# Hop stage of a graph transformer: the first two periods as lists of their own, and two MLP chunks moved behind the first scores

## The chip, the cores and the metric

The kernel runs on one core of a Trainium2 chip (trn2). The metric is the device time of one execution in microseconds, as the median of several runs. A profile is one further execution, recorded by the hardware profiler. The engines are PE (TensorE: matmuls, and PEld for its weight loads), DVE (VectorE), ACT (ScalarE), POOL (GpSimd) and SP (which issues DMAs here). Each works through its own list of instructions in order, and they wait for each other on semaphores.

## The reference

64 graphs of 128 nodes with 256 features go through two layers, each with 8 heads of 32.

```python
# layer 0: attention with an adjacency bias, then an MLP
nx = _ln(x, ln1_g, ln1_b)
scores = einsum(q, k) / sqrt(HD) + where(adj > 0, 0.1 * adj * adj, -inf)
x1 = x + (softmax(scores) @ v) @ wo + bo
x  = x1 + gelu(_ln(x1, ln2_g, ln2_b) @ w1 + b1) @ w2 + b2
# layer 1: masked attention, applied four times
scores = where(adj == 0, -16384.0, einsum(q, k))
pros = softmax(scores); z = z_init = v
for _ in range(4):
    z = 0.9 * (pros @ z) + 0.1 * z_init
out = layernorm(x + z) * gamma + beta
```

## The kernel before

The graphs are taken in 16 groups of four (`GROUPS`, `G`), each as two pairs. Three phases follow each other: attention of layer 0, its MLP, and layer 1, called the hop stage. Between them the activations of all groups stay in SBUF (`acts`). Products with weights are made in float32r, three matmuls for each (high by high, low by high, high by low part).

**MLP** (lines 1000 to 1140). A group has eight chunks of hidden features (`MC`). For each chunk PE makes an up product (`mlp_up`, line 182), ACT the gelu (line 1101), DVE splits it into a high and a low part (`split_hidden`, lines 1121 and 1123), and PE makes the down product (`down_chunk`, line 1071), which accumulates in banks 6 and 7. Down chunks follow two chunks behind the up chunks. The hidden buffers form a ring of four. In the last group PE transposes group 0 of the hop stage (`hop_transpose`, line 214) ahead of the last two down chunks, 6 and 7. Then `mlp_add_down` on DVE (line 191) adds the sum to `acts`.

**Hop stage** (from line 1142). For a group, PE makes eight chunks `project(g, 0..7)`: 0 and 1 are the transposes of the input (line 214), 2 and 3 are q, 4 and 5 are k (line 221), 6 and 7 are v of either pair (line 230). They use two PSUM banks in turn (`lin`), so a chunk waits until the one two before has been copied out: 0 and 1 wait for `z0_ready` of the group before, which DVE's `values` (line 1768) gives. ACT copies the high half of the transposes (line 1616), DVE makes the low half (`split_low_half`, line 200), and q waits for both (`lo_ready`). `scores(g, pair)` (line 243) fills four banks. For each of eight rounds (slots) DVE multiplies with `keep` (`keep_round`, line 1779) and adds the mask with a running minimum (`mask_round`, line 1793); ACT makes the exponentials (line 1638), DVE inverts their sums (`invert_sums`, line 1805), POOL multiplies (`normalise_round`, line 1302). Then PE transposes the probabilities in eight units (`transpose_probs`, line 1420), ACT copies them (line 1649), and four hops follow for each pair: `forward` (line 1429), ACT's `copy_hop` (line 1654), `back` (line 1439), DVE's `take_hop` (line 1819). The normalisation of the result ends a group. POOL also makes `keep` and `fill` of a group from the adjacency (`mask`, lines 1274 and 1277), 0.1 of the values (`z_parts`, line 1285) and the residual (line 1294). SP loads the adjacency of group g + 2 when `mask_ready` counts mask(g).

The order on each engine is written out by hand. One body, `for t in PERIODS`, stands for a period in which groups t + 1, t and t - 1 are worked on at once; it runs from t = -2, and conditions such as `if 0 <= t - 1 < GROUPS` leave out groups that do not exist. The loop is unrolled when the program is built. The last period and the end are lists of their own. So the first periods, t = -1 to 1, hold the same steps in the same order as the later ones, with those left out that have no group yet. `mlp_add_down` of the last group stands ahead of DVE's loop, and `mask(t)` of period t stands between normalising rounds 4 and 5 of the group before.

Of the kernel before, what the change touches and what calls it, by code (L numbers as in the profile page):

```python
# [10 lines left out]
B, N, F = 64, 128, 256  # L11
H = 8
# [3 lines left out]
GROUPS = B // G  # L16
# [4 lines left out]
PAIR = 2  # L21
# [20 lines left out]
def graph_transformer(nc, x, adj, vec_cols, vec_rows, wq, wk, wv, wo, w1, w2, hwq, hwk, hwv, out):  # L42
# [23 lines left out]
    with outer:  # L66
# [74 lines left out]
        h_hi_ready = sem("xsT_hi_ready")  # L141
        h_lo_ready = sem("xsT_lo_ready")
        tr = bank[4:6]

        def mlp_norm_stats(dve, g):
            for j in range(G):
# [854 lines left out]
        def mlp_phase():  # L1001
            s = ExitStack()
            with s:
# [153 lines left out]
        def hop_phase():  # L1157
            s = ExitStack()
            with s:
                xsT = xnT  # L1160
                z0_part = [sb(s, f"z0_part{i}", [128, G, F]) for i in range(2)]
                resid = [sb(s, f"resid{i}", [128, G, F]) for i in range(2)]
                probs = [sb(s, f"h_probs{i}", [128, PAIR, H, N]) for i in range(2)]
                least = [sb(s, f"h_least{i}", [128, PAIR * H]) for i in range(2)]
                sums = [sb(s, f"h_sums{i}", [128, PAIR, KH]) for i in range(2)]
                shares = [sb(s, f"shares{i}", [128, PAIR, KH]) for i in range(2)]
# [63 lines left out]

                PERIODS = range(-2, GROUPS - 1)
                last = GROUPS - 1


# [31 lines left out]
                def _(pool):  # L1268
# [45 lines left out]
                    def root_one(j):  # L1314
# [4 lines left out]
                        pool.wait_ge(one_var[j], 1)  # L1319
                        nc.gpsimd.tensor_tensor(rstd[:, n:n + 1], var_eps[:, n:n + 1], neg_half[:, n:n + 1], ALU.pow)\  # L1320
                            .then_inc(one_rstd[j], 1)

                    for t in PERIODS:
                        if 0 <= t - 1 < GROUPS:
# [57 lines left out]
                def _(pe):  # L1382
# [95 lines left out]
                    def back_one(hop, j):  # L1478
                        pe.wait_ge(one_copied[j], hop + 1)
                        for half in range(KH):  # L1480
                            transpose = nc.tensor.transpose(one_bank[j][:, half * 128:(half + 1) * 128],  # L1481
                                                            zT[1][:, j, half * N:(half + 1) * N], ident[:, :])
                        transpose.then_inc(one_back[j], 1)

                    for t in PERIODS:
                        if 0 <= t - 1 < GROUPS:
# [125 lines left out]
                def _(act):  # L1612
# [44 lines left out]
                    def copy_one(hop, j):  # L1657
                        act.wait_ge(one_fwd[j], hop + 1)
                        nc.scalar.activation(zT[1][:, j, :], one_bank[j][:, 0:F], ACT.Copy, scale=1.0 - ALPHA)\
                            .then_inc(one_copied[j], 1)  # L1660

                    for t in PERIODS:
                        if 0 <= t - 2 < GROUPS:
# [98 lines left out]
                def _(dve):  # L1762
# [114 lines left out]
                    def scale_one(j):  # L1877
# [194 lines left out]
```

## Time and profile before

| | us |
|---|---|
| median of 3 runs | 1219.44 (1218.2 to 1221.09) |
| the profiled execution | 1218.69 |
| its span | 1216.9 |
| PE busy | 1184.4 (97%) |
| DVE busy | 1002.6 (82%) |
| ACT busy | 817.3 (67%) |
| POOL busy | 638.8 (52%) |

Attention takes the span up to about 375 us, the MLP up to about 760 us, the hop stage the rest. Times in rows are counted from the start of the span. A row of an engine in order of time gives start, length, line, operation, output and input, how many instructions were merged, and in brackets how long the engine was idle before and what ended that. Lengths of matmuls overlap, since they are pipelined; the distance between two starts is what a block costs.

### The profile page before, as it was taken

To read this page: it belongs to the slowest core of one execution; us is meant where nothing else is said; L and a number is where in the kernel's file an instruction comes from. 1 tells how busy PE (TensorE), PEld (TensorE's weight loads), DVE (VectorE), ACT (ScalarE), POOL (GpSimd) and SP (SyncE) were. 2 spreads that over 40 slices of the span, in tenths; PEclk is the share of its full clock that TensorE was granted. 3 is DMA by queue.
4 is the path that set the end of the run, shared out by engine and by line. 5 is a ranking of instruction groups with operands and counts; after the bars stand their busy time and mean duration, and the time that the engine had idled before them with its cause. 6 is when DMAs were issued, how large, how long until landed. Compare 5 with 4: busy or idle time off the path is not lost. (4 is left out here: it accounts for less than half of the span.)

```text
span 1216.9 us, 36975 instructions
## 1 busy us (share of the span) xinstructions
PE 1184.4 (97%) x13418; PEld 1029.2 (85%) x13418; DVE 1002.6 (82%) x3878; ACT 817.3 (67%) x2791; POOL 638.8 (52%) x553
## 2 busy tenths in 40 slices
PE   9999999999997999999999999899999999999986
PEld 8788888888876999999999999688888888888875
DVE  7899989898874867766776775589999999999997
ACT  3799898998994223222222222689899899888984
POOL 6778878778763211211121120366776666667673
PEclk9899999999999999999999999899999999999999
DMA  5110110100001000000000000000010011000001
GB/s 184 47 54 28 35 46 28 54 28 28 27 2 45 1 1 0 0 0 0 0 0 0 0 0 9 10 11 29 29 37 29 28 42 33 29 29 28 29 20 46
DMA packets 15324, 31.79 MB, mean 26 GB/s; under 512 B 1600, under 2 KB 4672, under 8 KB 15168
## 3 DMA queue, kind: packets, MB, share of 16 engines
q1 hardware_dynamic: 12480, 25.96, 6.4%
q10 hardware_dynamic: 2688, 3.81, 0.9%
q8 instruction: 90, 1.47, 0.5%
q14 instruction: 66, 0.54, 0.1%
HBM read 21.38 MB, written 8.39 MB: 24 GB/s over the span
## 5 line engine op out<-in xcount | busy, mean ns | idle before, releaser
L1101 ACT ACTIVATE hid<-bank,b_folded 128x512 f32<-128x512 f32 x128 | 88.3, 691 | 252.5 <-PE bank L182 252.5
L1302 POOL TENSOR_TENSOR h_probs<-h_probs,shares 128x512 f32<-128x512 f32 x128 | 132.8, 1043 | 168.3 <-DVE shares L1805 168.1
L684 ACT ACTIVATE probs<-probs,least 128x128 f32<-128x128 f32 x512 | 198.5, 397 | 13.8 <-DVE least L786 11.3
L1638 ACT ACTIVATE h_probs<-h_probs,h_least 128x128 f32<-128x128 f32 x512 | 198.4, 398 | 3.5 <-DVE h_least L1793 3.2
L393 POOL TENSOR_TENSOR probs<-probs,a_shares 128x512 f32<-128x512 f32 x128 | 131.6, 1042 | 74.2 <-DVE a_shares L813 71.9
L1071 PE MATMUL bank<-w_hi,hid_hi 128*128 128x256 f32 x512 | 146.4, 286 | 1.8 <-DVE hid_lo L1123 1.8
L1121 DVE CAST hid_hi<-hid 128x512 fp32r<-128x512 f32 x128 | 85.0, 664 | 73.7 <-ACT hid L1101 73.7
L1071 PE MATMUL bank<-w_hi,hid_lo 128*128 128x256 f32 x512 | 145.6, 284 | 0.0
L1071 PE MATMUL bank<-w_lo,hid_hi 128*128 128x256 f32 x512 | 145.4, 284 | 0.0
L156 POOL TENSOR_SCALAR var_eps<-moments 128x4 f32<-128x4 f32 x16 | 3.7, 229 | 240.9 <-DVE moments L151 240.9
L1793 DVE CUSTOM_DVE_ANT_0 h_probs<-bank,fill 128x128 f32<-128x128 f32 x512 | 117.5, 285 | 9.8 <-DVE bank L1779 3.5
L1429 PE MATMUL bank<-h_probsT,z 128*32 128x128 f32 x3968 | 122.4, 274 | 1.9 <-DVE z L1819 1.9
L786 DVE CUSTOM_DVE_ANT_0 probs<-bank,bias 128x128 f32<-128x128 f32 x512 | 116.3, 284 | 9.5 <-PE bank L243 4.8
L1429 PEld LDWEIGHTS bank<-h_probsT,z 128*32 128x32 f32 x3968 | 104.2, 110 | 12.1 <-issue 4.9
L1071 PEld LDWEIGHTS bank<-w_hi,hid_hi 128*128 128x128 f32 x512 | 98.5, 192 | 6.1 <-DVE hid_lo L1123 2.0
L1071 PEld LDWEIGHTS bank<-w_lo,hid_hi 128*128 128x128 f32 x512 | 98.5, 192 | 3.7
L1638 ACT ACTIVATION_READ_ACCUMULATOR h_probs<-h_probs,h_least 128x1 f32 x512 | 101.6, 198 | 0.0
L182 PE MATMUL bank<-xnT_hi,w_hi 128*128 128x512 f32 x256 | 101.1, 395 | 0.0
L182 PE MATMUL bank<-xnT_hi,w_lo 128*128 128x512 f32 x256 | 100.8, 394 | 0.0
L684 ACT ACTIVATION_READ_ACCUMULATOR probs<-probs,least 128x1 f32 x512 | 100.6, 196 | 0.0
L182 PE MATMUL bank<-xnT_lo,w_hi 128*128 128x512 f32 x256 | 99.6, 389 | 0.0
L1071 PEld LDWEIGHTS bank<-w_hi,hid_lo 128*128 128x128 f32 x512 | 98.5, 192 | 0.0
(154 smaller groups left out, 3527.2 us busy)
## 6 DMA issues: line engine op xcount, KB each, us to landing
xin<-x_in SPq DMA_DIRECT2D x16, 512.0 KB, 3.6
out<-y SPq DMA_DIRECT2D x31, 256.0 KB, 2.1
adj_sb<-adj_in SPq DMA_DIRECT2D x16, 256.0 KB, 3.9
h_adj_sb<-adj_in SPq DMA_DIRECT2D x16, 256.0 KB, 3.1
acts<-w ACTq DMA_DIRECT2D x2, 1024.0 KB, 11.1
rows<-vec_rows ACTq DMA_DIRECT2D x1, 640.0 KB, 6.4
acts<-wq ACTq DMA_DIRECT2D x1, 256.0 KB, 4.7
acts<-wk ACTq DMA_DIRECT2D x1, 256.0 KB, 5.0
```

The lines of the kernel that those rows point to most:

```text
L156: nc.gpsimd.tensor_scalar(var_eps[:, :], moments[:, :, 1], EPS, None, ALU.add)\
L182: last = nc.tensor.matmul(bank[m % RING][:, :], w[:, k, m * 128:(m + 1) * 128], a[:, k, :], start=(n == 0), stop=(n == len(todo) - 1))
L393: nc.gpsimd.tensor_tensor(part, part, shares[slot % 2][:, :, :].unsqueeze(3) .broadcast_to([128, PAIR, KH, N]), ALU.mult).then_inc(normali ...
L684: last = nc.scalar.activation(probs[pair][:, j, h, :], probs[pair][:, j, h, :], ACT.Exp, scale=-1.0, bias=least[pair][:, j, h:h + 1], accu ...
L786: last = nc.vector.tensor_tensor_reduce(out=probs[pair][:, j, h, :], in0=score_bank[r][:, (2 * j + half) * N:(2 * j + half + 1) * N], in1= ...
L1071: last = nc.tensor.matmul(acc[j // 2][:, (j % 2) * F:(j % 2 + 1) * F], a[:, j * N:(j + 1) * N], w[:, m, :], start=(m == 0 and n == 0 and j ...
L1101: nc.scalar.activation(hid[m % RING][:, :], bank[m % RING][:, :], ACT.Gelu, bias=b1_folded[:, m:m + 1]).then_inc(gelu_done, 1)
L1121: nc.vector.tensor_copy(hid_hi[r][:, :], hid[r][:, :]).then_inc(hid_hi_ready, 1)
L1302: nc.gpsimd.tensor_tensor(part, part, shares[slot % 2][:, :, :].unsqueeze(3) .broadcast_to([128, PAIR, KH, N]), ALU.mult).then_inc(normali ...
L1429: product = nc.tensor.matmul(to[D * c:D * (c + 1), (2 * j + half) * N:(2 * j + half + 1) * N], z_[:, j, h * D:(h + 1) * D], probsT[pair][: ...
L1638: last = nc.scalar.activation(probs[pair][:, j, h, :], probs[pair][:, j, h, :], ACT.Exp, scale=-1.0, bias=least[pair][:, j * H + h:j * H + ...
L1793: last = nc.vector.tensor_tensor_reduce(out=probs[pair][:, j, h, :], in0=score_bank[r][:, q * N:(q + 1) * N], in1=fill[g % 2][:, PAIR * pa ...
```

## The change

The periods up to t = 1 are taken out of the loop, which now begins at t = 2, and their steps are written as one list on PE, ACT, DVE and POOL, in another order. On PE, `down_chunk` of the last MLP group is kept in a dictionary so that the hop stage can call it: chunks 6 and 7 come after `scores(0, 0)`, and chunks 4 and 5 after the hop transposes. On DVE `mlp_add_down` comes behind `invert_sums(0, 5)`. On POOL `mask(1)` comes right behind `mask(0)`. Since the last two down chunks read the MLP's weights and hidden parts while the hop stage already runs, one buffer of probabilities (`h_probs0`) gets memory at the end, the other the place of the first, and a tile that nothing uses (`under_w2`) fills the gap. Apart from that nothing changes in what is computed, or in how many instructions compute it.

```diff
@@ MLP, PE @@
-                            if m >= 2:
+                            if m >= 2 and (nxt or m < MC - 2):
                                 down_chunk(g, m - 2, early=not prev)
...
-                        for m in (MC - 2, MC - 1):
+                        for m in ((MC - 2, MC - 1) if nxt else (MC - 4, MC - 3)):
                             down_chunk(g, m, early=False)
 
                     run(pe, group)
+                    mlp_end["down_chunk"] = down_chunk
@@ hop stage, memory @@
-                probs = [sb(s, f"h_probs{i}", [128, PAIR, H, N]) for i in range(2)]
+                probs_behind = sb(s, "h_probs1", [128, PAIR, H, N])
+                sb(s, "under_w2", [128, PAIR, H, N])
...
+                probs = [sb(s, "h_probs0", [128, PAIR, H, N]), probs_behind]
...
-                PERIODS = range(-2, GROUPS - 1)
+                PERIODS = range(2, GROUPS - 1)
@@ POOL @@
+                    mask(0)
+                    mask(1)
+                    normalise_round(0, 0)
...
+                    normalise_round(0, 5)
+                    z_parts(0)
+                    normalise_round(0, 6)
+                    normalise_round(0, 7)
+                    normalise_round(1, 0)
@@ PE @@
+                    down_chunk = mlp_end["down_chunk"]
+                    project(0, 2)
+                    project(0, 3)
+                    project(0, 4)
+                    project(0, 5)
+                    scores(0, 0)
+                    project(0, 6)
+                    down_chunk(GROUPS - 1, MC - 2, early=False)
+                    project(0, 7)
+                    project(1, 0)
+                    project(1, 1)
+                    down_chunk(GROUPS - 1, MC - 1, early=False)
+                    scores(0, 1)
+                    project(1, 2)
+                    project(1, 3)
+                    transpose_probs(0, 0)
+                    project(1, 4)
+                    transpose_probs(0, 1)
+                    transpose_probs(0, 2)
+                    project(1, 5)
+                    transpose_probs(0, 3)
+                    project(1, 6)
+                    scores(1, 0)
+                    forward(0, 0, 0)
+                    project(1, 7)
+                    back(0, 0, 0)
+                    project(2, 0)
+                    project(2, 1)
+                    transpose_probs(0, 4)
+                    forward(0, 0, 1)
+                    transpose_probs(0, 5)
+                    project(2, 2)
...
+                    project(2, 7)
+                    back(0, 1, 1)
+                    scores(2, 0)
+                    forward(1, 0, 0)
+                    forward(0, 1, 2)
@@ ACT @@
+                    project(0, 2)
+                    project(0, 3)
+                    project(0, 4)
+                    project(0, 5)
+                    exponentials(0, 0)
+                    exponentials(0, 1)
+                    project(1, 0)
+                    project(1, 1)
+                    exponentials(0, 2)
+                    exponentials(0, 3)
+                    project(1, 2)
+                    exponentials(0, 4)
+                    project(1, 3)
+                    copy_probs(0, 0)
+                    exponentials(0, 5)
...
@@ DVE @@
+                    keep_round(0, 0)
+                    keep_round(0, 1)
+                    mask_round(0, 0)
+                    keep_round(0, 2)
+                    mask_round(0, 1)
+                    values(0, 0)
+                    keep_round(0, 3)
+                    values(0, 1)
+                    mask_round(0, 2)
+                    invert_sums(0, 0)
+                    mask_round(0, 3)
+                    split_low_half(dve, 1, 0, hi_ready, lo_ready)
+                    invert_sums(0, 1)
+                    split_low_half(dve, 1, 1, hi_ready, lo_ready)
+                    invert_sums(0, 2)
+                    keep_round(0, 4)
+                    mask_round(0, 4)
+                    invert_sums(0, 3)
...
+                    mask_round(0, 7)
+                    invert_sums(0, 5)
                     mlp_add_down(dve, GROUPS - 1)
+                    values(1, 0)
...
```

## Rows read from the trace of the kernel before

**Rows 1.** The page, part 1: busy time and share of the span, by engine.

```profile
PE 1184.4 (97%) x13418; PEld 1029.2 (85%) x13418; DVE 1002.6 (82%) x3878; ACT 817.3 (67%) x2791; POOL 638.8 (52%) x553
```

**Rows 2.** Short windows: length, each engine's busy us and count, granted clock (PEclk), DMA.

```profile
765.00:770.00 5.00, 4.41 (x59) 3.92 (x57) 2.94 (x11) 2.48 (x5) 0.00 (x0) 1.00 0.01 3
...
770.00:775.00 5.00, 1.78 (x6) 1.32 (x7) 4.18 (x20) 3.55 (x16) 0.58 (x1) 0.68 0.00 0
...
785.00:790.00 5.00, 3.88 (x55) 3.27 (x53) 2.77 (x19) 5.00 (x19) 4.41 (x4) 1.00 0.09 18
...
790.00:795.00 5.00, 4.08 (x65) 3.56 (x60) 4.42 (x22) 4.34 (x20) 2.08 (x2) 1.00 0.11 40
```

**Rows 3.** The same view, one period's length later in the hop stage.

```profile
847.00:874.00 27.00, 27.00 (x443) 23.80 (x441) 26.08 (x110) 24.35 (x87) 18.33 (x17) 1.00 0.10 32
```

**Rows 4.** PE in order of time: start, length, operation, count, idle before and releaser.

```profile
768.81 0.60 PE L214 MATMUL bank<-ident,acts 128*128 128x128 f32 x4
...
771.80 1.09 PE L214 MATMUL bank<-ident,acts 128*128 128x128 f32 x4 [2.39 <-DVE z L1768]
...
774.30 0.79 PE L221 MATMUL bank<-xnT_hi,wq_hi 128*128 128x512 f32 x1 [1.41 <-DVE xnT_lo L200]
...
784.17 1.09 PE L1420 MATMUL bank<-ident,h_probs 128*128 128x128 f32 x8 [0.80 <-POOL h_probs L1302]
```

**Rows 5.** The same view: first instructions of blocks around the change of stages.

```profile
756.24 0.37 PE L1071 MATMUL bank<-w_hi,hid_hi 128*128 128x256 f32 x1
...
759.19 0.40 PE L221 MATMUL bank<-xnT_hi,wq_hi 128*128 128x512 f32 x1
...
764.66 0.28 PE L230 MATMUL bank<-wv_hi,xnT_hi 128*128 128x256 f32 x1
...
766.18 1.17 PE L243 MATMUL bank<-h_kT,h_qT 32*128 32x128 f32 x32
...
779.25 1.17 PE L243 MATMUL bank<-h_kT,h_qT 32*128 32x128 f32 x32
```

**Rows 6.** ACT in order of time, the same stretch.

```profile
754.21 0.69 ACT L1101 ACTIVATE hid<-bank,b_folded 128x512 f32<-128x512 f32 x1 [2.13 <-PE bank L182]
...
764.86 0.69 ACT L1627 ACTIVATE h_kT<-bank,cols 128x512 f32<-128x512 f32 x1 [0.67 <-PE bank L221]
...
765.56 1.28 ACT L1638 ACT_TABLE_LOAD   x1
```

**Rows 7.** DVE in order of time, the same stretch.

```profile
755.40 0.69 DVE L1123 TENSOR_TENSOR hid_lo<-hid,hid_hi 128x512 fp32r<-128x512 f32 x1
...
756.72 1.29 DVE L200 TENSOR_TENSOR xnT_lo<-bank,xnT_hi 128x512 fp32r<-128x512 f32 x2 [0.63 <-ACT xnT_hi L1108]
...
768.38 0.29 DVE L1793 CUSTOM_DVE_ANT_0 h_probs<-bank,fill 128x128 f32<-128x128 f32 x1 [0.19 <-DVE bank L1779]
...
769.23 0.70 DVE L1779 TENSOR_TENSOR bank<-bank,keep 128x512 f32<-128x512 f32 x1
```

**Rows 8.** POOL in order of time, from the last MLP groups on.

```profile
728.10 2.02 POOL L1274 TENSOR_SCALAR fill<-h_adj_sb 128x512 f32<-128x512 int32 x1
...
774.42 1.04 POOL L1302 TENSOR_TENSOR h_probs<-h_probs,shares 128x512 f32<-128x512 f32 x1 [43.48 <-DVE shares L1805]
```

**Rows 9.** DVE in order of time, beside POOL's work in the MLP.

```profile
725.91 2.39 DVE L1121 CAST hid_hi<-hid 128x512 fp32r<-128x512 f32 x1 [0.37 <-ACT hid L1101]
...
729.23 0.41 DVE L1121 CAST hid_hi<-hid 128x512 fp32r<-128x512 f32 x1
```

**Rows 10.** PE in order of time, two waits where attention gives way to the MLP.

```profile
374.81 1.53 PE L479 MATMUL bank<-ident,probs 128*128 128x128 f32 x12 [1.44 <-POOL probs L393]
...
388.81 0.39 PE L1071 MATMUL bank<-w_hi,hid_hi 128*128 128x256 f32 x1 [1.84 <-DVE hid_lo L1123]
```

**Rows 11.** Short windows, one behind either of these two waits.

```profile
375.00:376.00 1.00, 1.00 (x11) 1.00 (x11) 0.00 (x1) 0.49 (x2) 1.00 (x1) 1.00 0.00 0
...
389.00:390.00 1.00, 1.00 (x8) 1.00 (x8) 0.96 (x3) 0.00 (x0) 0.00 (x0) 0.75 0.78 259
```

More of the change, by code:

```diff
@@ L143, in graph_transformer @@
         tr = bank[4:6]
+        mlp_end = {}
         def mlp_norm_stats(dve, g):
@@ L1321, in root_one @@
                             .then_inc(one_rstd[j], 1)
+                    mask(0)
+                    mask(1)
+                    normalise_round(0, 0)
+                    normalise_round(0, 1)
+                    normalise_round(0, 2)
+                    normalise_round(0, 3)
+                    normalise_round(0, 4)
+                    normalise_round(0, 5)
[3 more added lines that the diff above has]
+                    normalise_round(1, 0)
                     for t in PERIODS:
@@ L1483, in back_one @@
                         transpose.then_inc(one_back[j], 1)
+                    down_chunk = mlp_end["down_chunk"]
[30 more added lines that the diff above has]
+                    project(2, 2)
+                    back(0, 0, 1)
+                    transpose_probs(0, 6)
+                    project(2, 3)
+                    transpose_probs(0, 7)
+                    forward(0, 0, 2)
+                    forward(0, 1, 0)
+                    scores(1, 1)
+                    project(2, 4)
+                    back(0, 1, 0)
+                    project(2, 5)
+                    back(0, 0, 2)
+                    transpose_probs(1, 0)
+                    forward(0, 1, 1)
+                    forward(0, 0, 3)
+                    transpose_probs(1, 1)
+                    project(2, 6)
+                    transpose_probs(1, 2)
+                    back(0, 0, 3)
+                    transpose_probs(1, 3)
+                    project(2, 7)
[3 more added lines that the diff above has]
+                    forward(0, 1, 2)
                     for t in PERIODS:
@@ L1660, in copy_one @@
                             .then_inc(one_copied[j], 1)
+                    project(0, 2)
[13 more added lines that the diff above has]
+                    exponentials(0, 5)
+                    copy_probs(0, 1)
+                    project(1, 4)
+                    copy_probs(0, 2)
+                    project(1, 5)
+                    copy_probs(0, 3)
+                    exponentials(0, 6)
+                    exponentials(0, 7)
+                    copy_hop(0, 0, 0)
+                    exponentials(1, 0)
+                    project(2, 0)
+                    project(2, 1)
+                    exponentials(1, 1)
+                    copy_hop(0, 0, 1)
+                    copy_probs(0, 4)
+                    copy_probs(0, 5)
+                    exponentials(1, 2)
+                    copy_probs(0, 6)
+                    copy_probs(0, 7)
+                    project(2, 2)
+                    exponentials(1, 3)
+                    project(2, 3)
+                    copy_hop(0, 1, 0)
+                    project(2, 4)
+                    copy_hop(0, 0, 2)
+                    exponentials(1, 4)
+                    exponentials(1, 5)
+                    copy_probs(1, 0)
+                    project(2, 5)
+                    copy_hop(0, 0, 3)
+                    copy_probs(1, 1)
+                    copy_hop(0, 1, 1)
+                    copy_probs(1, 2)
+                    copy_probs(1, 3)
+                    exponentials(1, 6)
+                    exponentials(1, 7)
+                    copy_hop(1, 0, 0)
+                    copy_hop(0, 1, 2)
+                    exponentials(2, 0)
+                    project(3, 0)
+                    project(3, 1)
+                    exponentials(2, 1)
+                    copy_hop(1, 0, 1)
+                    copy_probs(1, 4)
                     for t in PERIODS:
@@ new lines, in _ @@
+                    mask_round(0, 3)
[6 more added lines that the diff above has]
+                    invert_sums(0, 3)
+                    keep_round(0, 5)
+                    keep_round(0, 6)
+                    mask_round(0, 5)
+                    mask_round(0, 6)
@@ new lines, in _ @@
+                    keep_round(0, 7)
+                    invert_sums(0, 4)
+                    mask_round(0, 7)
+                    invert_sums(0, 5)
+                    mlp_add_down(dve, GROUPS - 1)
+                    values(1, 0)
+                    keep_round(1, 0)
+                    invert_sums(0, 6)
+                    mask_round(1, 0)
+                    keep_round(1, 1)
+                    invert_sums(0, 7)
+                    values(1, 1)
+                    take_hop(0, 0, 0)
@@ new lines, in _ @@
+                    mask_round(1, 1)
+                    split_low_half(dve, 2, 0, hi_ready, lo_ready)
+                    split_low_half(dve, 2, 1, hi_ready, lo_ready)
+                    invert_sums(1, 0)
+                    keep_round(1, 2)
+                    invert_sums(1, 1)
+                    mask_round(1, 2)
+                    keep_round(1, 3)
+                    mask_round(1, 3)
+                    take_hop(0, 0, 1)
+                    invert_sums(1, 2)
+                    keep_round(1, 4)
@@ new lines, in _ @@
+                    keep_round(1, 5)
+                    invert_sums(1, 3)
+                    mask_round(1, 4)
+                    take_hop(0, 1, 0)
+                    mask_round(1, 5)
+                    take_hop(0, 0, 2)
+                    invert_sums(1, 4)
+                    keep_round(1, 6)
+                    keep_round(1, 7)
+                    mask_round(1, 6)
+                    mask_round(1, 7)
+                    values(2, 0)
+                    invert_sums(1, 5)
+                    take_hop(0, 0, 3)
@@ new lines, in _ @@
+                    final_stats(0, 0)
+                    values(2, 1)
+                    take_hop(0, 1, 1)
+                    keep_round(2, 0)
+                    invert_sums(1, 6)
+                    keep_round(2, 1)
+                    mask_round(2, 0)
+                    invert_sums(1, 7)
+                    mask_round(2, 1)
+                    take_hop(1, 0, 0)
+                    keep_round(2, 2)
+                    take_hop(0, 1, 2)
+                    split_low_half(dve, 3, 0, hi_ready, lo_ready)
@@ L1884, in _ @@
+                    invert_sums(2, 0)
+                    split_low_half(dve, 3, 1, hi_ready, lo_ready)
                     for t in PERIODS:
```

## The prediction

> **What bounds the kernel now.** The page comes first: matmuls fill 97% of the span [rows 1], so what is to be had lies in a few places. One of them is the change from the MLP to the hop stage, so the second view is the table of short windows over it [rows 2]. Read PE's busy time against the window's length and the granted clock beside it. From 765 to 795 us PE stands idle for 0.59 + 3.22 + 1.12 + 0.92 us in four of the windows and 0.80 us ahead of 784.17 [rows 2, 4], together 6.65, and in one window the clock is 0.68. Everywhere else PE is the engine to feed: in a later period of the hop stage it is busy 27.00 of 27 us, with DVE at 26.08, ACT at 24.35 and POOL at 18.33 [rows 3]. So a microsecond of PE that is saved in the change of stages should reach the end, as nothing behind it stands still on PE. The third view is PE in order of time, with what ended each idle stretch [rows 4]: the transposes of group 1 (line 214) wait 2.39 us for values (DVE line 1768), the first projection of group 1 waits 1.41 us for the low half of its input, and the first probabilities are waited for 0.80 us behind POOL. These are all one pattern: group 0 has been projected, group 1 has not, and PE has nothing in its list but the next link of one chain.
>
> **What the old order costs: 6.65 + 2.7.** The idle time is 6.65 us. The slow clock costs more on top. The projections q of group 1 run from 774.30 to 779.25, 4.95 us for 12 matmuls; the four q and k blocks of group 0 ran at full clock from 759.19 to 764.66, 5.47 us for 24, so 2.73 for 12 [rows 4, 5]. That is 2.22 us. The four transposes at 771.80 took 1.09 us where the four before took 0.60 [rows 4], another 0.49. Together 9.35 us, which is the most that filling this place can give.
>
> **What the change does with it.** (1) The last two down chunks of the MLP, 756.24 to 759.19, are 2.95 us of PE work [rows 5] that needs nothing from the hop stage. They move behind the first scores and behind the transposes of group 1, where PE waited. They add no work. Their wait (for the split of the hidden chunk) has long been met there, and what is queued behind it on PE loses nothing. Who waits for them is mlp_add_down, which moves on DVE behind the reciprocal of round 5; its only reader in this stretch is the first forward product of group 0, which stands behind three more projection blocks and two scores in the new list. Two DVE instructions of the common size (two such take 1.29, so 0.60 apart [rows 7]) fall where DVE waits for PE anyway. I cost them at nothing; without that cover it would be 1.2 us.
>
> (2) With chunks 4 and 5 now behind the hop transposes, up chunk 7 follows up chunk 6 at once. The low half for the first projection must be ready 0.8 (transposes) plus 2.9 (two chunks) = 3.7 us after up chunk 7. Before that come gelu of chunk 7 (0.69, and about 0.2 to start [rows 6]), its split (a cast of 0.41 and a difference of 0.69) and two low halves (1.29) [rows 7, 9]: 3.3 us, 3.4 with what lies between. Slack 0.3, cost 0; bounds 0 to 0.5.
>
> (3) mask(1) leaves the middle of POOL's normalising rounds and stands right behind mask(0), at about 731 us, where POOL sleeps for 43 us afterwards [rows 8]. mask_ready then comes earlier, and with it SP's load of the adjacency of group 3; its buffer is free, and SP has nothing else due, so the earlier transfer costs nothing. On the other side, mask(1) now runs beside DVE's splits of the MLP. The mask's first half takes 2.02 us [rows 8], and during it a cast of DVE took 0.41 us [rows 9], its usual time; so the cost here is 0. (The Trainium skill, SBUF — State Buffer, "Who interferes with whom", says that GpSimd and a DVE copy in its two-port mode exclude each other for a whole instruction. The cast at 725.91, beside the add of b2 on POOL just ahead of the mask, took 2.39 us and agrees; the cast at 729.23, beside the mask, took 0.41 and does not [rows 8, 9]. By the rule the split of chunk 7 of group 14 would end some 1.7 us later. Such a split is done at 756.09 in the last group and its down chunk starts about 757.7, halfway through the pair [rows 5], so 1.6 us are covered and the sum would be 0.1 us worse.)
>
> (4) The rest is order. Where does PE wait in the new lists? I walked them with the durations of before.
> - First scores: straight behind k of group 0, so behind the copy of k on ACT: that copy starts 0.20 after the block's end and lasts 0.69 [rows 5, 6], with 0.08 to reach PE: **0.97 us**. Before, a v block of 1.52 (764.66 to 766.18) hid it. The table load of 1.28 on ACT [rows 6] falls behind the copy, and the exponentials that need it come 3 us later: 0.
> - Transposes of group 1, second half: they need values(0,1), which on DVE stands behind four keeps, two masks and one values. A mask takes 0.85 (768.38 to 769.23), a keep or a values 0.60 when it does not feed the next instruction [rows 7]: 6 x 0.60 + 2 x 0.85 and some 0.2 at either end for handing over, 5.7 us after the scores. PE meanwhile has two v blocks, one down chunk and four transposes, 5.05: **0.65 us**. Before, the two waits at this place were 2.39 and 1.41.
> - First transposes of probabilities: the second scores, then on DVE a keep of 0.70 with 0.19 behind it, a mask of 0.85 and the reciprocal [rows 7], then one normalising round (1.04) on POOL [rows 8], with 0.3 for handing over: 3.2 us. PE has two q blocks, 2.87: **0.33 us**. This chain loses mask(1) and the slow q projections.
> - Two more, before the second half of group 2's transposes and before its q: **0.15 and 0.20 us**.
> New waits 2.3 us. None of them is over 1 us. After waits of up to 1.44 us no fall of the clock shows; after one of 1.84 us the next microsecond shows 0.75 and after that of 2.39 us its window shows 0.68 [rows 2, 4, 10, 11], so I take full clock (2.4 GHz) through the new stretch.
>
> (5) float32r blocks in a row are broken into 14 runs where there were 12; the first matmul of a run is 0.09 longer (0.37 against 0.28 [rows 5]) and the one before it about as much: 0.3 us. (6) At the end of the lists DVE stands about 0.5 us and ACT 1.7 us later against PE than before, because the scores of group 2 come after its last v block and not before it. DVE has 0.9 and ACT 2.7 us of room per period [rows 3], so they catch up within one or two; 0.3 us, bounds 0 to 1.5. (7) The new place of one probability buffer costs nothing: same shape, same access.
>
> **Sum.** -6.65 - 2.70 + 2.30 + 0.30 + 0.30 = **-6.45 us**, say -6.5. The profiled execution took 1218.69 us with a span of 1216.9, 0.75 below the median of the runs, 1219.44; against that median the forecast is **1212.9**.
>
> **Rivals.** *DVE is the bound.* At 26.08 of 27 us DVE is nearly as full as PE, and a busy PE may be a pipelined one. Then what counts is when DVE gets through its list, which in my walk is 0.5 us later against PE: -6.0, 1213.4. For it: DVE's share; against it: PE never waits for DVE in these periods. (The Trainium skill, Perfetto Trace Analysis, "Identifying the Most-Contended Engine", asks for the busy share of weight loads in place of matmuls; that is 23.80 of 27 here [rows 3], below DVE, and by that rule DVE is the bound and the time this one.)
>
> *The clock falls in a new gap.* The first scores now stand between two waits, 0.97 and 0.65 us, with the stretch of small matmuls between. One fall costs what it cost before, 2.7 us: -3.8, **1215.6**. Against it: gaps of 0.80 to 1.44 us left the clock at 1.00 [rows 4, 10, 11].
>
> *The lists are out of step.* Each engine's list fixes the order, so one late item holds all behind it. Two places, each late by the length of one v block (1.52 us, as above), would cost 3.0 us: -3.5, **1215.9**. For it: ACT is nearly full from 777 us on in the walk. If four places are late, nothing is left: **1219**.
>
> *Slower: the lag does not decay.* ACT and DVE enter the 13 steady periods later against PE. If PE's list then waits once in every period for DVE, and DVE in turn for PE, the period is longer by that wait for good. From 0.5 us a period (13 x 0.5 = 6.5) it eats the gain; at 0.8 us it gives +10.4 - 6.5, **1223.3**. Against it: DVE's 0.9 us of room a period.
>
> **How the numbers follow.** Forecast 0.53 (its own range 1211.3 to 1214.6), DVE bound 0.10, clock 0.14, lists out of step 0.15 (half of it within 0.2%), lag 0.08. A measurement can tell some 0.2%, 2.4 us. Faster than 1217.0: 0.53 + 0.10 + 0.14 + 0.05 = 0.82; within: 0.10; slower: 0.08. The range goes from all 9.35 us won (1210.1) up to the half-lost cases and a little beyond, 1217.3.
>
> **What would show it.** Right: in the profile after, PE idle between the last up chunk and the second period's end is about 2.3 us in pieces under 1 us, the longest before the first scores; the granted clock stays at 1.00 there; later periods stay at 26.9 us. The clock rival shows as 0.5 windows behind the first scores; the out-of-step rival as waits over 1 us on PE for ACT or POOL; the lag as idle PE in rows of later periods. Wrong would be a wait that I have not listed, above all on the low half before the first projection, where I count on 0.3 us of slack.

## The result and the profile after

Measured side by side, the kernel after takes **1213.44 us** (median of 7 runs, 1210.52 to 1215.89) where the kernel before takes 1219.44 (7 runs, 1218.20 to 1223.95). The ratio is 0.9938, with a 95% interval of 0.9924 to 0.9952. The forecast of 1212.9, its range and its sign hold. The profile shows that the gain in the place itself is larger than forecast, though, and that is what most of this section is about.

To see it, take one stretch that both kernels share: from the first up product of the last MLP group to the first back transposes of group 1, with which the loop's common body (t = 2) begins. I call it the **stage**. These are its first and last rows, PE in order of time (start, length, line, operation, tile, count), before and then after:

```profile
735.80 0.40 PE L182 MATMUL bank<-xnT_hi,w_hi 128*128 128x512 f32 x1
...
819.10 0.60 PE L1439 MATMUL bank<-ident,zT 128*128 128x128 f32 x4
```

```profile
740.95 0.40 PE L184 MATMUL bank<-xnT_hi,w_hi 128*128 128x512 f32 x1
...
767.85 1.17 PE L245 MATMUL bank<-h_kT,h_qT 32*128 32x128 f32 x32 [0.78 <-ACT h_kT L1704]
...
774.67 0.63 PE L216 MATMUL bank<-ident,acts 128*128 128x128 f32 x4 [0.57 <-DVE z L1904]
...
780.98 0.65 PE L1440 MATMUL bank<-ident,h_probs 128*128 128x128 f32 x4 [0.18 <-POOL h_probs L1309]
...
815.99 0.66 PE L1459 MATMUL bank<-ident,zT 128*128 128x128 f32 x4
```

The stage took 83.30 us before and takes 75.04 after: **8.26 us less**. The three rows with brackets in the middle are all the waits that PE has left in it, 1.53 us together, against 6.65 before [rows 4 and the windows of rows 2]. The 2.39 and 1.41 us around group 1's transposes have become one wait of 0.57, and the 0.80 ahead of the first probabilities has become 0.18. The 0.78 is new.

The short windows answer to rows 2 and 3 (length, busy us and count of PE, PEld, DVE, ACT, POOL, then granted clock, DMA share, GB/s). First a window of before that rows 2 leave out, then after:

```profile
775.00:780.00 5.00, 5.00 (x36) 3.81 (x38) 1.79 (x12) 2.79 (x13) 4.24 (x3) 0.64 0.00 0
```

```profile
765.00:770.00 5.00, 4.22 (x51) 3.41 (x49) 0.84 (x2) 2.74 (x4) 0.00 (x0) 1.00 0.00 0
770.00:775.00 5.00, 4.43 (x37) 4.09 (x36) 5.00 (x26) 3.68 (x17) 0.00 (x0) 1.00 0.00 0
775.00:780.00 5.00, 5.00 (x57) 4.35 (x56) 4.63 (x28) 4.24 (x19) 3.20 (x4) 1.00 0.02 3
780.00:785.00 5.00, 4.82 (x28) 3.83 (x27) 4.89 (x30) 5.00 (x21) 2.33 (x3) 1.00 0.00 2
785.00:790.00 5.00, 5.00 (x88) 4.46 (x87) 2.98 (x12) 5.00 (x21) 4.21 (x3) 1.00 0.01 3
...
841.00:868.00 27.00, 26.92 (x452) 23.75 (x444) 26.08 (x109) 24.16 (x87) 18.34 (x17) 1.00 0.10 32
```

The granted clock is 1.00 (2.4 GHz) in every window of the stage. Before, it was down in two of them, 0.68 [rows 2] and 0.64, and not in one, as the prediction reads; its price is taken from the slow rows themselves and holds. PE is full from 785 us on, where 1.12 and 0.92 us were missing [rows 2]. A later period is what it was [rows 3]: DVE busy 26.08 of 27 us, PE nearly all. The page's first line shows how little the averages tell: matmuls fill 98% instead of 97% [rows 1].

```profile
PE 1185.2 (98%) x13418; PEld 1030.0 (85%) x13418; DVE 1001.8 (83%) x3878; ACT 817.5 (67%) x2791; POOL 638.9 (53%) x553
```

From the stage's end to the end of the span it is 397.8 us before (1216.9 - 819.10) and 398.1 after (1214.1 - 815.99). So the end should come 8.26 - 0.3 = 8.0 us earlier, and the medians differ by 6.0 only. In the two profiled executions the missing part lies ahead of the stage, where of the change only `mask(1)` on POOL runs: it begins at 735.80 in one and at 740.95 in the other. Does the change itself delay the start? If stage and remainder repeat, the span of a run (its time less 1.8 us), less 481.1 for before or 473.1 for after, gives its start: 735.3 to 741.4 in 35 runs of before, median 737.6, and 735.5 to 741.0 in 13 of after, median 737.9. So by this estimate the start varies alike in both, and the last section shows it for one and the same kernel. The profiled execution of after, 1215.89 us, is the longest of its seven runs. A second set of runs on another occasion (e10) gave 1212.20 against 1220.51, 8.3 us. The shortest runs of the two kernels on record are 1218.20 and 1210.42, the longest 1224.28 and 1215.89: 7.8 and 8.4 us apart, as the stage says.

### The profile page after: what moved, and what is told of

Same layout as the page of the kernel before. It is cut to its first block and busy times, and to the rows that moved or that the text cites. A ratio compares the mean times of both kernels' runs of the same rounds, so it can differ in the third digit from the quotient of the medians.

```text
span 1214.1 us, 36975 instructions
## 1 busy us (share of the span) xinstructions
PE 1185.2 (98%) x13418; PEld 1030.0 (85%) x13418; DVE 1001.8 (83%) x3878; ACT 817.5 (67%) x2791; POOL 638.9 (53%) x553
```

## The experiments

All are read by the stage, since that doesn't hold the variation of the start. "Idle" is the sum of PE's bracketed waits in it.

| kernel | starts at | stage | PE idle | stage end to span end | median us (runs) | ratio to before, 95% |
|---|---|---|---|---|---|---|
| before | 735.80 | 83.30 | 6.65 | 397.8 | 1219.44 (7) | |
| after | 740.95 | 75.04 | 1.53 | 398.1 | 1213.44 (7) | 0.9938, 0.9924 to 0.9952 |
| e1 new lists alone | 739.76 | 77.69 | 3.78 | 398.0 | 1215.84 (6) | 0.9948, 0.9931 to 0.9965 |
| e2 down chunks alone | 737.88 | 77.95 | 3.37 | 397.7 | 1216.46 (5) | 0.9956, 0.9940 to 0.9972 |
| e4 before + filler | 735.16 | 80.84 | 4.08 | 397.7 | 1217.54 (10) | 0.9984, 0.9967 to 1.0001 |
| e7 before + buffer places | 739.94 | 83.13 | 6.54 | 397.7 | 1222.59 (1) | |
| e3 mask(1) late | 741.29 | 76.04 | 2.47 | 398.0 | 1217.08 (1) | |
| e5 transposes grouped | 738.89 | 77.26 | 3.31 | 398.0 | 1215.93 (1) | |
| e6 last chunk cut | 736.02 | 74.83 | 1.09 | 398.0 | 1210.67 (1) | |
| e9 the same, timed | 737.98 | 74.80 | 1.10 | 398.1 | 1212.67 (6) | 0.9939, 0.9924 to 0.9954 |
| e8 and scores by half | 741.11 | 74.34 | 0.32 | 398.0 | 1215.02 (6) | 0.9939, 0.9919 to 0.9959 |
| e10 after again | 740.96 | 75.05 | 1.53 | 398.0 | 1212.20 (6) | 0.9930, 0.9914 to 0.9946 |

**e1: the lists without the moved chunks.** From the kernel after:

```diff
-                            if m >= 2 and (nxt or m < MC - 2):
+                            if m >= 2:
...
-                        for m in ((MC - 2, MC - 1) if nxt else (MC - 4, MC - 3)):
+                        for m in (MC - 2, MC - 1):
...
-                    down_chunk(GROUPS - 1, MC - 2, early=False)
...
-                    down_chunk(GROUPS - 1, MC - 1, early=False)
```

> The changed kernel with the last two down chunks back ahead of the hop stage's first projection, all lists otherwise as changed. Measured between the first up matmul of the last MLP group and the first back transposes of group 1 (before 83.30 us, after 75.04). Theory (the two chunks are filler for DVE's chain behind the first scores): PE waits 2.9 us more there, 78.0, and 80.5 if the clock falls in gaps of 1.3 to 1.5 us. Rival (the order of the lists does it, the chunks' place is indifferent): 75.0 to 75.5. Whole time: 3 to 5.5 us above the changed kernel by the theory, equal to it by the rival.

**e2: the moved chunks without the lists.** From the kernel before (the MLP, buffer and `mlp_end` parts of the change, and in the loop):

```diff
+                        if t == 0:
+                            down_chunk(GROUPS - 1, MC - 2, early=False)
...
+                        if t == 0:
+                            down_chunk(GROUPS - 1, MC - 1, early=False)
...
-                    mlp_add_down(dve, GROUPS - 1)
...
+                        if t == 0:
+                            mlp_add_down(dve, GROUPS - 1)
```

> The kernel before with the memory of the change and the last two down chunks moved alone: one ahead of the transposes of group 1, one behind them, the final add of the MLP behind the reciprocal of round 5; every other step in the order of before. Theory: the 3.8 us of waiting at group 1's transposes and q shrink to about 1.6, and the clock no longer falls (2.7): stage 78.1, that is 5.2 below before, and 3.1 above the changed kernel, which has the later waits (2.65 us in before) filled as well. Rival (only the whole lists work, since DVE and ACT keep their order): under 2 us gained, stage over 81.3.

Stage 77.69 and 77.95: the lists alone win 5.61 us, the chunks alone 5.35, both 8.26. The two gains overlap by 2.70 us (5.61 + 5.35 - 8.26). PE in order of time, e1 and one window of it, then e2:

```profile
775.18 0.63 PE L216 MATMUL bank<-ident,acts 128*128 128x128 f32 x4 [1.40 <-DVE z L1902]
776.38 0.63 PE L216 MATMUL bank<-ident,acts 128*128 128x128 f32 x4 [0.57 <-DVE z L1902]
...
778.03 1.17 PE L245 MATMUL bank<-h_kT,h_qT 32*128 32x128 f32 x32 [1.03 <-DVE h_least L1927]
```

```profile
775.00:780.00 5.00, 3.13 (x43) 2.44 (x44) 4.96 (x25) 4.65 (x22) 2.30 (x3) 1.00 0.00 0
```

```profile
770.99 0.63 PE L216 MATMUL bank<-ident,acts 128*128 128x128 f32 x4 [0.95 <-DVE z L1779]
...
782.93 0.66 PE L1426 MATMUL bank<-ident,h_probs 128*128 128x128 f32 x4 [0.94 <-DVE h_least L1804]
```

No wait is as long as the old 2.39 in either, and in either the clock is 1.00 in every window, even in e1's where PE is busy 3.13 of 5 us. So what the halves share is above all the clock: each of them keeps it up, and it can be won only once. The rows of q and of the input's transposes, which are at full clock in both, make 2.40 of the 2.70. The other 0.30 is 1.03 of waits that both shorten, less 0.73 in the remaining rows, most of which either part alone makes longer. The whole time of e1 was expected 3 to 5.5 us above after; by the two ratios of after it is 1.2 to 2.2 above, with overlapping intervals, which does not bear that out.

**e4: filler in the old gap.** Is it the clock, or the idle time itself? The kernel before, with 18 matmuls whose result nothing reads in the 2.39 us gap:

```diff
+                        if t == 0:
+                            pe.wait_ge(x2_added, GROUPS * 2)
+                            for n in range(18):
+                                nc.tensor.matmul(bank[6][:, 0:F], wq_s[0][:, 0, 0:128], wk_s[0][:, 0, :],
+                                                 start=True, stop=True)
```

> The kernel before with 18 more matmuls of 256 columns, whose result nothing reads, in the 2.39 us wait between the two halves of group 1's transposes (about 2.2 us at full clock): more work, no step moved. Theory (the slow clock behind that wait costs 2.7 us on the path): the granted clock stays at 1.00 and the stage falls from 83.30 to 80.6. Rival (what is gained on slow matmuls is waited for at the next link, POOL's or DVE's): stage 82.5 to 83.5. Third: the gap of 1.41 us behind it alone lets the clock fall: 83.3.

```profile
771.16 0.63 PE L214 MATMUL bank<-ident,acts 128*128 128x128 f32 x4 [0.24 <-DVE z L1773]
773.20 0.50 PE L221 MATMUL bank<-xnT_hi,wq_hi 128*128 128x512 f32 x1 [1.41 <-DVE xnT_lo L200]
...
776.14 1.17 PE L243 MATMUL bank<-h_kT,h_qT 32*128 32x128 f32 x32
...
781.07 1.09 PE L1420 MATMUL bank<-ident,h_probs 128*128 128x128 f32 x8
```

```profile
770.00:775.00 5.00, 3.35 (x20) 2.63 (x19) 4.58 (x20) 3.08 (x13) 1.69 (x2) 1.00 0.00 0
```

The first matmul of q is 0.50 long after a wait of 1.41 where it was 0.79 after the same wait [rows 4], the four transposes 0.63 where they were 1.09, and the window's clock is 1.00 instead of 0.68 [rows 2]. The stage is 80.84, **2.46 us shorter with work added and nothing moved**. That is the clock by itself: from the second transposes to the second scores it is 4.98 us (771.16 to 776.14) instead of 7.45, and from there to the first transposes of probabilities 4.93 instead of 4.92 [rows 4, 5], so what is won is not waited for again. It rests on one profile of e4; but the clock fell behind the 2.39 us gap in both profiles that have it (before, e7) and is 1.00 through the stage in all ten that don't. The whole time doesn't tell it from no change (0.9967 to 1.0001): its ten runs spread from 1215.47 to 1221.44.

**e7: the buffer places alone.** From the kernel before, only `probs_behind`, `under_w2` and the later `h_probs0`.

> The kernel before with the new places of the two probability buffers alone. All theories: stage 83.3 within 0.1 us. It shows how far the stage repeats while the whole time moves by some microseconds from run to run.

Stage 83.13, 0.17 less than before and so 0.07 outside of what was expected; the waits are 2.39 and 1.41 again, and 0.70 where it was 0.80. The places cost nothing, and give nothing beyond that.

**e3: mask(1) back behind round 4.** From the kernel after:

```diff
                     mask(0)
-                    mask(1)
...
                     normalise_round(0, 4)
+                    mask(1)
```

> The changed kernel with mask(1) on POOL back between the normalising rounds 4 and 5 of group 0. Stage as before, 75.04 us in the changed kernel. Theory: in the changed kernel POOL has 0.17 to 0.70 us of idle time between these rounds and the scaled values; 2.7 us of mask push the last round of group 0 past the point where PE transposes unit 4, by about 1.0: 76.0. Rival (POOL at half load has room, the place of mask(1) is indifferent): 75.0 to 75.2.

**e5: the probabilities' transposes kept together.** From the kernel after:

```diff
-                    transpose_probs(0, 0)
                     project(1, 4)
+                    project(1, 5)
+                    transpose_probs(0, 0)
                     transpose_probs(0, 1)
                     transpose_probs(0, 2)
-                    project(1, 5)
```

> The changed kernel with the first four transposes of probabilities together behind both k projections of group 1, as in the order before, on PE alone; ACT's list stays. Theory (the lists fit together, ACT's is the tight one there): ACT has the copy of the first transposed unit ahead of the exponentials of round 5 and stands still some 2 us for it; PE waits later for ACT: stage 76.5 to 77.1. Rival (PE's order is free there): 74.8 to 75.0, as one wait of 0.18 and one break between kinds of matmuls go.

76.04 and 77.26 (0.16 above the expected range of e5): 1.0 and 2.2 us longer than after, each by one wait, e3's first and e5's second, with the row of ACT that stands ahead of it:

```profile
793.68 0.66 PE L1440 MATMUL bank<-ident,h_probs 128*128 128x128 f32 x4 [0.94 <-POOL h_probs L1309]
```

```profile
785.65 0.39 PE L232 MATMUL bank<-wv_hi,xnT_hi 128*128 128x256 f32 x1 [1.96 <-ACT h_kT L1704]
```

```profile
782.41 0.60 ACT L1726 ACTIVATE h_probsT<-bank 128x512 f32<-128x512 f32 x1 [2.21 <-PE bank L1440]
```

In e3 POOL makes the mask while rounds wait to be normalised. In e5 ACT stands still for 2.21 us, as its next step is the copy of the first transposed unit, which PE now makes only behind both k blocks. The copies of k come later in ACT's list, and PE's v, which needs a bank of theirs, waits 1.96 us in turn. So single places in the order are worth 1 to 2 us each.

**e6 and e8: less waiting still.** e6 puts half of the last down chunk ahead of the second transposes of group 1, where after waits 0.57; e8 also issues the first scores half by half.

```diff
                     project(1, 0)
+                    down_chunk(GROUPS - 1, MC - 1, early=False, part=(0, 1))
                     project(1, 1)
-                    down_chunk(GROUPS - 1, MC - 1, early=False)
+                    down_chunk(GROUPS - 1, MC - 1, early=False, part=(2, 3))
```

```diff
+                        if g == 0 and pair == 0:
+                            for half in range(KH):
+                                pe.wait_ge(proj_copied, 3 + half)
...
```

> The changed kernel with the last down chunk cut in two: two of its four graphs between the halves of group 1's transposes, two behind them. Theory (from the first scores on DVE works without a break and the second scores wait for its fourth mask): the 0.57 us wait of the second half of the transposes goes, and comes back but for some 0.25 before the second scores: 74.8 to 75.0. Rival (that wait is PE's own order): 74.4 to 74.5.

> The changed kernel with the last down chunk cut in two (as in e6) and the first scores issued half by half: the 16 matmuls of half 0 wait for the third copy of q and k alone, the 16 of half 1 for the fourth. Theory (PE's list bounds the stage, and PE's 0.78 us ahead of the first scores is a wait for the last k copy of ACT): the first 16 matmuls, about 0.55 us of the 1.17 us of the 32, run in those 0.78 us, the wait falls to some 0.2 us, and as the work of DVE that hangs on the scores moves ahead by the same amount, the later 0.31 us ahead of the second scores stays as it is: stage 74.83 - 0.55 = about 74.3 us, PE idle in it some 0.5 us. Rival (the stage hangs on the chain of copies, masks and exponentials, not on PE's list): the 0.55 us come back as a wait later in the stage, 74.8 us.

e6 gave 74.83 and e8 74.34. In e8 the scores (now line 1428) follow the last k matmul without a bracketed wait, and one such wait is left in the stage. (The row of scores is 1.57 long instead of 1.17: the second 16 matmuls wait inside it, which makes it 0.4 longer where a wait of some 0.2 was expected.)

```profile
766.84 0.39 PE L223 MATMUL bank<-xnT_lo,wk_hi 128*128 128x512 f32 x1
767.16 1.57 PE L1428 MATMUL bank<-h_kT,h_qT 32*128 32x128 f32 x32
768.66 0.39 PE L232 MATMUL bank<-wv_hi,xnT_hi 128*128 128x256 f32 x1
...
776.04 1.17 PE L245 MATMUL bank<-h_kT,h_qT 32*128 32x128 f32 x32 [0.32 <-DVE h_least L1943]
```

That last wait is DVE's. In after, DVE works without a break from the first scores to the mask that the second scores need, which ends where the low half begins:

```profile
769.16 1.30 DVE L1915 TENSOR_TENSOR bank<-bank,keep 128x512 f32<-128x512 f32 x2 [8.18 <-PE bank L245]
...
776.19 0.69 DVE L202 TENSOR_TENSOR xnT_lo<-bank,xnT_hi 128x512 fp32r<-128x512 f32 x1
```

So there the bound of the stage changes over to DVE's list. (In e1, where the chunks don't fill the gaps, the same wait is the 1.03.) With the chunks in place it appears only once the wait of 0.57 is gone: e6 takes away waits of 0.57 and 0.18 and gets 0.31 back there, and with 0.23 more outside of waits (0.17 of it in the down chunks, now in one more piece) 0.21 remains.

**e9 and e10: the kernels of e6 and of after once more**, on the same chip as e8.

> The kernel of e6 once more, timed. Theory: the stage 74.83 us as in e6, 0.2 us under the changed kernel, which the whole time can't tell from it: ratio to the kernel before 0.992 to 0.996. Rival (the 1210.67 us of e6 come from the edit): ratio 0.991 or less.

> The changed kernel itself, on the same chip as e8 and e9. Theory: the stage 75.0 us with 1.5 us of PE idle as in the first profile, ratio 0.9938 within its interval of 0.9924 to 0.9952. The other reading (the time of its first profile, 1215.89 us, and its late start, are of the kernel and not of the execution): the first up matmul of the last MLP group again at about 741 us; if the start varies from one execution to the next, anywhere from 735 to 741 us.

The stages repeat within 0.03 us (74.80, 75.05). The profiled execution of e10 starts late again, at 740.96, which by itself would speak for a late start of this kernel; but again it is the longest of its set, whose runs go from 1210.42 to 1215.77, and by their spans start at 735.5 to 740.9. The 1210.67 us of e6 was not the edit: timed, it is at 1212.67, beside 1212.20 of after. By the stage e8 is 0.7 us better than after; the whole time can't tell it (0.9939 and 0.9930 with overlapping intervals). So no version beats the change by an amount that the whole time shows, and where the stage started in an execution decides more than these edits.

## Why the prediction held, step by step

**The mechanism** is as stated: waits of one chain on PE, and a clock that one of them pulled down. e4 separates the two; e1 and e2 show that either part of the change alone keeps the clock up.

**How the prediction judged the clock** is weaker than it looks, though it came out right. It went by the length of the waits: up to 1.44 us no fall, a fall after 1.84 and 2.39. The 1.41 among them is no evidence, as the clock was down already when it began. And it left out a longer wait near its rows 10, at the end of attention (before, then after; each with a window behind it):

```profile
366.51 1.09 PE L479 MATMUL bank<-ident,probs 128*128 128x128 f32 x8 [2.43 <-POOL probs L393]
```

```profile
367.00:368.00 1.00, 0.60 (x6) 0.37 (x4) 0.94 (x10) 1.00 (x7) 0.00 (x0) 1.00 0.03 8
```

```profile
370.75 2.65 PE L481 MATMUL bank<-ident,probs 128*128 128x128 f32 x12 [2.42 <-POOL probs L395]
```

```profile
371.00:372.00 1.00, 1.00 (x7) 1.00 (x6) 0.89 (x8) 1.00 (x6) 0.00 (x0) 0.50 0.03 8
```

The same wait stands in all twelve profiles; the clock fell behind it in nine and stayed at 1.00 in before, e2 and e4. So a wait of 2.4 us may pull the clock down or not, and its length alone does not decide.

**Part (1), the moved chunks**: from the first up product to the first q it is 20.49 us instead of 23.39, 2.90 less for 2.95 read from the rows. **Part (2), the slack of the low half**: no wait appears ahead of q; the low half is ready at 760.97 and q starts at 761.44, so the slack was 0.47 for 0.3. **Part (7)**: nothing, by e7. **Part (6), the handover**: stage end to span end is 397.7 to 397.8 us in the kernels with the old lists and 398.0 to 398.1 in those with the new ones, the 0.3 us of the sum. The lag decays; that rival and the slower side with it are out.

**Part (3), mask(1) in the MLP.** POOL and DVE in order of time, after:

```profile
730.76 2.40 POOL L1043 TENSOR_TENSOR acts<-acts,rows 128x1024 f32<-128x1024 f32 x1 [3.07 <-DVE xn L167]
733.24 2.02 POOL L1281 TENSOR_SCALAR fill<-h_adj_sb 128x512 f32<-128x512 int32 x1
...
736.14 1.92 POOL L1281 TENSOR_SCALAR fill<-h_adj_sb 128x512 f32<-128x512 int32 x1
```

```profile
731.05 2.39 DVE L1124 CAST hid_hi<-hid 128x512 fp32r<-128x512 f32 x1 [0.37 <-ACT hid L1104]
733.47 0.98 DVE L1126 TENSOR_TENSOR hid_lo<-hid,hid_hi 128x512 fp32r<-128x512 f32 x1
...
736.69 0.43 DVE L1124 CAST hid_hi<-hid 128x512 fp32r<-128x512 f32 x1 [1.17 <-ACT hid L1104]
```

The new mask (736.14) runs beside a cast of 0.43 us, the usual length, so the cost is the 0 that the rows gave. (The subtract at 733.47, beside the start of mask(0), took 0.98 where 0.69 is usual, but it did so in before too, at 728.33; beside the new mask it took 0.69.) (The exclusion that the Trainium skill, SBUF — State Buffer, "Who interferes with whom", states is again there beside the add, 2.39 us, and not beside the mask.) What the move is worth was not in the prediction as a number: 1.0 us, by e3.

**The step that was mis-sized: old and new waits were counted in different measures.** The stage without handover was forecast at -6.65 - 2.70 + 2.30 + 0.30 = -6.75 and came out at -8.26. Half of the difference lies in the brackets: -5.12 instead of -4.35, as the new waits are 1.53 and not 2.30. The other half lies in the time outside of brackets, 3.14 less instead of 2.40. That time, from each row of PE to the start of the next less the bracket there, by operation:

| us in the stage, outside of brackets | before | after | |
|---|---|---|---|
| q | 10.77 | 8.78 | -1.99 |
| transposes of the input | 3.54 | 2.86 | -0.68 |
| transposes of probabilities | 5.98 | 5.25 | -0.73 |
| down chunks | 11.54 | 11.73 | +0.19 |
| all else | 44.82 | 44.89 | +0.07 |
| sum | 76.65 | 73.51 | -3.14 |

The clock is the q row and 0.49 of the next, together 2.5, where 2.70 was forecast and e4 gave 2.46. More runs of matmuls cost 0.19 in the down chunks and little elsewhere, for a forecast of 0.30. What was missing is the third row. A unit of four transposes costs 0.41 us when work follows (780.98 to 781.39 in after) and 0.65 when a wait follows (before, from 786.20 to 787.04, less the wait of 0.19 there). The bracket begins where the last matmul ends, and leaves out by how much that matmul is longer than the distance to the next start in a run. I call this the **tail**, here 0.24. In before the third row has three of them: ahead of the two bracketed waits, and inside the pair of units at 799.00, whose second unit follows 0.66 later, with a wait on PEld and none on PE that is long enough for a bracket:

```profile
786.20 0.66 PE L1420 MATMUL bank<-ident,h_probs 128*128 128x128 f32 x4 [0.94 <-DVE h_least L1793]
787.04 0.66 PE L1420 MATMUL bank<-ident,h_probs 128*128 128x128 f32 x4 [0.19 <-DVE h_least L1793]
...
799.00 1.31 PE L1420 MATMUL bank<-ident,h_probs 128*128 128x128 f32 x8
```

```profile
799.66 0.42 PEld L1420 LDWEIGHTS bank<-ident,h_probs 128*128 128x128 f32 x4 [0.30 <-DVE h_least L1793]
```

The same at the first scores (PE, then ACT, after):

```profile
766.68 0.39 PE L223 MATMUL bank<-xnT_lo,wk_hi 128*128 128x512 f32 x1
...
781.39 0.48 PE L223 MATMUL bank<-xnT_hi,wk_hi 128*128 128x512 f32 x1
```

```profile
767.11 0.69 ACT L1704 ACTIVATE h_kT<-bank,cols 128x512 f32<-128x512 f32 x1 [0.67 <-PE bank L223]
```

In a run these matmuls start every 0.23 us; here the next starts 1.17 later, at 767.85. The wait costs 0.94 us and its bracket says 0.78, 0.16 less. The prediction took the old waits from brackets and walked the new ones from start to start. In its own measure the walk was right: the three waits that came were forecast at 0.97 + 0.65 + 0.33 = 1.95 and are 1.53 in brackets plus tails of 0.16, 0.22 and 0.16, so 2.07. The two smallest, 0.15 and 0.20, did not come. The old side lacked seven such tails, at 0.16 to 0.24 an estimate of 1.1 to 1.7 us. Measured is the 0.73 of the third row and the 0.19 that the clock leaves of the second; the rest can't be read by itself, as new tails stand in the rows of q, of k and of the input's transposes.

One slip in the chances: the 0.15 for lists out of step is entered as 0.05 faster and 0.10 within, which is two thirds within and not half.

**The rivals.** *Clock*: it did not fall, with no wait over 0.78 and 1.00 in every window. *Lists out of step*: no wait over 1 us on PE for ACT or POOL; e3 and e5 show that it would have taken one step in a wrong place, at 1.0 and 2.2 us. *DVE as the bound*: not for the stage of this change, where PE's waits, their tails and the clock make up the gain, and where e4 gains by PE's clock alone; but DVE is next, 0.3 us further on (e6, e8). What each period of the loop hangs on was not tried.

**The whole time** was forecast at -6.5 and measured at -6.0 in the first comparison. With a stage that gains 8.0 to the end, that closeness is in part luck: a gain forecast too small by 1.5 met seven runs of after that started late, by the estimate above at 738.5 in the median where the seven of before started at 736.5. Over all runs on record the medians are 1220.51 (35 runs) and 1212.83 (13), 7.7 apart.

## What to carry to other kernels

Where two stages meet, look for a gap on PE behind which the granted clock is down, and cost it as gap plus slow clock. Here either half of the change, or 18 useless matmuls, got the clock back, and a second remedy didn't get it again. Don't tell from the length of a gap alone whether the clock will fall. Count old and new waits in the same measure, from start to start; the bracketed idle time leaves out the tail of the last matmul, 0.16 to 0.24 us here. Read an edit of a few microseconds from a stage with fixed first and last rows, since a start that varies by more than the edit hides it in the whole time.

## What the hardware showed that was not expected

The start of the kernel, the same code in all of them, takes a different time from one execution to the next. The kernel of e6 and e9 reached the stage at 736.02 in one profile and at 737.98 in the other, and the six runs of e8 fall into two near 1210 (1209.87, 1210.13) and four from 1214.83 to 1215.34. The windows of the start show where, after first and e6 second:

```profile
10.00:20.00 10.00, 9.50 (x43) 8.45 (x44) 8.05 (x27) 1.77 (x3) 8.51 (x8) 0.66 0.69 254
...
30.00:40.00 10.00, 9.81 (x68) 7.98 (x68) 9.47 (x41) 5.03 (x23) 3.90 (x4) 0.66 0.26 81
...
50.00:60.00 10.00, 7.72 (x73) 6.38 (x72) 9.74 (x47) 7.67 (x30) 8.78 (x7) 0.83 0.01 2
```

```profile
10.00:20.00 10.00, 9.55 (x58) 8.47 (x58) 8.21 (x27) 3.64 (x6) 8.54 (x8) 1.00 0.72 265
...
30.00:40.00 10.00, 10.00 (x38) 8.52 (x38) 9.85 (x53) 5.94 (x26) 6.42 (x6) 0.60 0.23 73
...
50.00:60.00 10.00, 9.98 (x112) 7.66 (x111) 9.72 (x48) 8.85 (x36) 9.56 (x9) 1.00 0.01 3
```

The stretches at the lower clock fall in other places: early and again at 30 to 40 and 50 to 60 us in the one, at 30 to 40 above all in the other, and the first 60 us hold 418 matmuls against 476. At POOL's third mask of edges the one is 3.64 us behind (44.02 against 40.38), at the stage 4.93. The pattern belongs to the execution and not to the kernel: before (start of the stage at 735.80) shows the windows of e6, e8 and e10 (741.11 and 740.96) those of after, and e9, the kernel of e6, stands between, with 0.83 at 10 to 20 us and a start at 737.98. The wait at the end of attention adds some 0.9 us where the clock falls behind it: from there to the next long wait it is 8.30 us in before (366.51 to 374.81 [rows 10]) and 9.20 in after (370.75 to 379.95). What makes the clock fall in one place or the other was not tried.
